# Cross attention: which tiles of the probabilities the DMA turns, and which engine makes their two halves

## The chip, the cores and the metric

One core of a Trainium2 chip. The metric is device time in microseconds (us) of one launch, the median of three runs. Engines are named as the profile names them: PE (TensorE), PEld (its weight loads), DVE (VectorE), ACT (ScalarE), POOL (GpSimd), SP (the queue that issues the DMAs).

## The reference, cut to what matters

The program is a decoder of two layers over 8 sequences of 256 rows of width 256. The change touches one of its six stages, the cross attention of the first layer:

```
q = rmsnorm((x @ Wq + bq) per head) * qn      # 16 heads of 128
k = rmsnorm((ctx @ Wk + bk) per head) * kn    # 4 key/value heads
v = ctx @ Wv + bv                             # context of 1601 rows
scores = q @ k.T / sqrt(128) + mask           # 256 x 1601 for each head
probs  = softmax(scores)
x = layernorm(x + (probs @ v) @ Wo)
```

1601 context rows are 13 tiles of up to 128 rows; the last has 65.

## The kernel before

**What is computed where.** `cross_stage` (line 647) works through 8 sequences. Each has 32 units of 128 query rows by one head; the code calls such a unit a head too, with index `n`, and two of them a pair `m`. Every product is made of f16 pairs: a number is split into a high part (its f16 cast) and a low part (number minus high part, in f16), and a product takes three passes: high by high, high by low, low by high (`PASSES`).

For a head, PE makes 128 x 1601 scores in four chunks (512, 512, 512, 65 columns; line 1004). DVE adds the mask, keeps a running extreme and writes them to `sc[n % 3]` (line 1277). ACT takes the exponential in place in two pieces (line 1144): columns 0 to `CUT` first (`exp_head`), the rest second (`exp_done`). The probabilities then have rows of queries on the partitions, but the product with `v` (`mix`, line 1042) needs context rows there, so each of the 13 tiles is turned, in one of two ways:

- **By DMA** (tiles 0 to `DT` - 1, here 0 to 7): POOL casts `sc` to f16 into `stage_hi` (`split`, line 890), then subtracts to make `stage_lo` (line 892). SP issues a transposing DMA for each (`turn_hi`, line 832; `turn_lo`, line 836) into `pT`. `stage_hi` and `stage_lo` are rings of three.
- **By PE** (tiles 8 to 12): PE transposes f32 tiles into PSUM (`turn_probs`, line 1013), four tiles in one group and the 65-row tile in another. ACT casts the high part out of PSUM (line 1127), DVE makes the low part (line 1257).

`mix` of a pair takes 13 tiles x 3 passes of 256 columns, in eight parts `x` = 0 to 7, in the order of `mix_tiles`: the tiles that PE turned come first. Where `x == first_d`, PE waits for the DMAs of both heads of the pair (lines 1036 to 1038).

**What sets the order.** Time is cut into slots; each engine runs the same list of slots, in order, and does in each what the tables say (lines 719 to 755). A sequence has slots h = 0 to 143. Head n has its scores in slots 4(n-2) to 4(n-2)+3, its exponentials in 4(n-1) and 4(n-1)+2, its split in 4n-3. Its PE transposes are in slots 4n+2 (four tiles) and 4n+3 (one tile). Pair m is mixed in slots 8(m+1) to 8(m+1)+7. Tile 0 is in part 3, so the wait for the DMAs of heads 2m and 2m+1 stands in slot 8(m+1)+3. SP issues the high turn one slot after the split in its own list, the low turn two slots after.

Other work shares these queues. Once a pair, DVE divides the output by the sum (`divide`, line 1301), ACT casts it (`output_hi`, line 1158, in slots 5 mod 8) and POOL makes its low part (`output_lo`, line 896, in slots 6 mod 8, behind the split). Once in 16 slots a query block is projected (PE slot 8 mod 16); its scaling is three POOL instructions (`scaled`, lines 872, 874, 879) in slot 15 mod 16, ahead of the split of slot 1 mod 16. SP loads a bias row block (line 825) in slot 9 mod 16. In the first four of such 16 slots it loads a piece of the next sequence's context (line 814) in slot 10 mod 16; three of the four pieces have 512 KB. Slots 120 to 143 make the keys and values of the next sequence; each key block puts the three `scaled` instructions on POOL.

The order inside a slot matters. On ACT it is: squares of a query, cast of turned probabilities (`probs_hi`), `spread_copy`, `output_hi`, then `exp`. On DVE: `probs_lo`, then `divide`, then the maxima of the slot's scores. A semaphore makes `probs_lo` wait for `probs_hi` of the same group.

POOL's own order in a slot (lines 921 to 926):

```
                if t in scaled_at:
                    scaled(scaled_at[t])
                if t in split_at:
                    split(*split_at[t])
                if t in out_lo_at:
                    output_lo(*out_lo_at[t])
```

Of the kernel before, what the change touches and what calls it, by code (L numbers as in the profile page):

```python
# [18 lines left out]
F16 = mybir.dt.float16  # L19
# [6 lines left out]
P = 128  # L26
# [620 lines left out]
def cross_stage(k, x_in, x_out, early, ctxT_in, mask_in, wq, bq, wk, bk, wv, bv, wo, qn, kn):  # L647
# [13 lines left out]
    N = NKV * HD  # L661
    DJ = 2
    DT = DJ * G
# [24 lines left out]
    sc = [s.sb(f"sc{n}", [P, E]) for n in range(3)]  # L688
    stage = s.sb("stage", [P, 6 * DT * P], F16)
    stage_hi = [stage[:, DT * P * n:DT * P * (n + 1)] for n in range(3)]  # L690
    stage_lo = [stage[:, DT * P * (3 + n):DT * P * (4 + n)] for n in range(3)]
    xT_p = [s.xT[:].rearrange("p c s -> p (c s)").bitcast(F16)[:, n * DC * S:(n + 1) * DC * S]
# [25 lines left out]

    scores_at, probs_at, exp_at, split_at, mix_at, key_at, query_at, v_at = {}, {}, {}, {}, {}, {}, {}, {}
    spread_at, weigh_at, divide_at, out_hi_at, out_lo_at, out_at = {}, {}, {}, {}, {}, {}  # L720
    raw_at, sum_at, scaled_at, kturn_at, qturn_at, xturn_at, sum_slot = {}, {}, {}, {}, {}, {}, {}
    for i in range(B):
        h = base(i)
        for n in range(HEADS):
            for j in range(SLOTS):
                scores_at[h + SLOTS * (n - 2) + j] = (i, n, j)
                if j >= DJ:
                    probs_at[h + SLOTS * n + j] = (i, n, j)
            for part in range(2):
                exp_at[h + SLOTS * (n - 1) + 2 * part] = (i, n, part)  # L730
            split_at[h + SLOTS * n - (3 if n < HEADS - 1 else 0)] = (i, n)
        for m in range(PAIRS):
# [44 lines left out]
    for x, (kind, what) in enumerate(t_order):  # L777
# [7 lines left out]
    head = lambda i, n: HEADS * i + n  # L785
    d_before = lambda i, n: 16 * (i * len(range(n % 3, HEADS, 3)) + n // 3)

# [6 lines left out]
        "of_ready", "oT_hi", "oT_ready", "y_ps", "x_biased", "ctx_hi", "ctx_ready", "c_loaded", "bn_made", "mv_made", "nmean_ready", "shift_ready"))  # L794
    turned_hi_d, turned_lo_d = ([s.sem(f"turned_{a}_d{n}") for n in range(3)] for a in ("hi", "lo"))
    mask_loaded, bq_loaded = [s.sem(f"mask_loaded{c}") for c in range(NC)], s.sem("bq_loaded")
    x_slot = [s.sem(f"x_slot{n}") for n in range(2)]

    with nc.Block() as block:
        @block.sync  # L800
        def _(sp):
# [25 lines left out]
            def turn_hi(i, n):  # L827
                m = n // 2
                if n % 2 == 0 and pair(i, m) >= 2:
                    sp.wait_ge(pv_ps, pair(i, m) - 1)  # L830
                sp.wait_ge(split_hi, head(i, n) + 1)
                sp.dma_start_transpose(pT_d[m % 2][:, 0:DT, n % 2, :], stage_hi[n % 3]).then_inc(turned_hi_d[n % 3], 16)

            def turn_lo(i, n):
                sp.wait_ge(split_lo, head(i, n) + 1)
                sp.dma_start_transpose(pT_d[n // 2 % 2][:, DT:2 * DT, n % 2, :], stage_lo[n % 3])\
                  .then_inc(turned_lo_d[n % 3], 16)

# [6 lines left out]
            for t in slots:  # L845
# [9 lines left out]
                if y < len(queries) and t in raw_at and raw_at[t] == queries[y - 1]:  # L855
                    load_bq(y)
                    y += 1
                if t - 1 in split_at:
                    turn_hi(*split_at[t - 1])
                if t - 2 in split_at:  # L860
# [6 lines left out]
        def _(pool):  # L867
# [16 lines left out]
            def split(i, n):  # L884
                p, hi, lo = sc[n % 3][:, 0:CUT], stage_hi[n % 3], stage_lo[n % 3]
                if d_before(i, n):
                    pool.wait_ge(turned_hi_d[n % 3], d_before(i, n))
                    pool.wait_ge(turned_lo_d[n % 3], d_before(i, n))
                pool.wait_ge(exp_head, head(i, n) + 1)
                pool.tensor_copy(hi, p).then_inc(split_hi, 1)  # L890
                pool.wait_ge(split_hi, head(i, n) + 1)
                pool.tensor_tensor(lo, p, hi, ALU.subtract).then_inc(split_lo, 1)  # L892

# [41 lines left out]
        def _(pe):  # L935
# [90 lines left out]
            def mix(i, m, x):  # L1026
# [8 lines left out]
                if x == first_d:  # L1035
                    for n in (2 * m, 2 * m + 1):
                        pe.wait_ge(turned_hi_d[n % 3], d_before(i, n) + 16)
                        pe.wait_ge(turned_lo_d[n % 3], d_before(i, n) + 16)
                g = m // 2 % NKV
# [49 lines left out]
        def _(act):  # L1089
# [49 lines left out]
            def exp(i, n, part):  # L1139
                act.wait_ge(nmx_ready, head(i, n) + 1)  # L1140
                if i >= 1:
                    act.wait_ge(rsum_half, pair(i - 1, n // 2) + 1)
                piece = sc[n % 3][:, 0:CUT] if part == 0 else sc[n % 3][:, CUT:E]
                act.activation(piece, piece, ACT.Exp, bias=nmx[:, n % 3:n % 3 + 1], scale=-1.0,  # L1144
                               accum_out=sums[:, n, part:part + 1]).then_inc(exp_done if part else exp_head, 1)

            def spread_copy(i, m):
                x = t_index["r", (i, m)]
                if pair(i, m) >= 2:
                    act.wait_ge(of_ready, pair(i, m) - 1)  # L1150
                act.wait_ge(t_ps, x + 1)
                act.copy(rbc[m % 2], t_bank(x)[:, 0:2 * P]).then_inc(t_act, 1)
# [21 lines left out]
            for t in slots:  # L1174
# [17 lines left out]
                if t in exp_at:  # L1192
                    exp(*exp_at[t])
                if h == 13 and i >= 1 or t == LAST - 1:
                    normalised(B - 1 if t == LAST - 1 else i - 1)
# [2009 lines left out]
```

## Time and profile before

| | us |
|---|---|
| median of three runs | 3055.55 (3055.23 to 3061.48) |
| the profiled execution | 3054.2 |
| its span in the trace | 3052.4 |
| PE busy | 2833.1 (93% of the span) |
| DVE busy | 2195.8 (72%) |
| POOL busy | 1935.2 (63%) |
| ACT busy | 1834.6 (60%) |
| DMA queue q1, share of 16 engines | 47.5% |

The profiled execution is 1.8 us longer than its span. The cross stage's probabilities are turned from 218.5 us to about 2015 us; the other five stages are not touched. An engine's share over the whole span mixes stages with different limits, so the table only says that PE is the first to look at.

### The profile page before, as it was taken

The numbers are of one execution on the slowest core, as the hardware profiler recorded it, in microseconds if no ns is written. First come the engines' busy times: TensorE is split into PE (matmuls) and PEld (weight loads), VectorE is DVE, ScalarE is ACT, GpSimd is POOL, SyncE is SP. The second block draws the span as 40 slices with busy tenths as digits, with TensorE's granted clock in tenths as the row PEclk, the third lists the DMA queues.
The fourth block names the chain that finished last, engine by engine and source line by source line (L and its number), as shares of the span: only waits on it lengthen the run. The fifth ranks groups of instructions, "written<-read, shape, count | busy, mean of one in ns | idle before, by whom it ended". The sixth has DMA issues, their size and how long they took to land. (4 is left out here: it accounts for less than half of the span.)

```text
span 3052.4 us, 64996 instructions
## 1 busy us (share of the span) xinstructions
PE 2833.1 (93%) x21844; PEld 1996.8 (65%) x21844; DVE 2195.8 (72%) x6543; ACT 1834.6 (60%) x4200; POOL 1935.2 (63%) x1844
## 2 busy tenths in 40 slices
PE   7889989999999999999999999979789999978889
PEld 6747757756756756756766766756467777755666
DVE  4567777767767777767767767745578888865656
ACT  6746646646646646546646646645477787765653
POOL 2358767768767777767767766733366666648831
PEclk9999999999999999999999999989899999989999
DMA  4017627627626727627637635652245454536600
GB/s 150 29 28 144 102 50 142 109 49 134 111 52 132 117 50 127 121 48 127 119 54 126 116 60 98 112 120 71 61 83 95 90 94 90 91 75 215 197 27 29
DMA packets 794887, 293.15 MB, mean 96 GB/s; under 512 B 720944, under 2 KB 768568, under 8 KB 794556
## 3 DMA queue, kind: packets, MB, share of 16 engines
q1 hardware_dynamic: 794558, 288.98, 47.5%
q8 instruction: 179, 2.93, 0.4%
q14 instruction: 150, 1.23, 0.1%
HBM read 100.13 MB, written 12.58 MB: 37 GB/s over the span
## 5 line engine op out<-in xcount | busy, mean ns | idle before, releaser
L1042 PE MATMUL ps<-cross_pT_sb,cross_v_sb 128*128 128x256 f16 (+1 forms) x4992 | 703.0, 273 | 4.9 <-DVE cross_pT_sb L1257 4.9
L1144 ACT ACTIVATE cross_sc_sb<-cross_sc_sb,cross_nmx_sb 128x1024 f32<-128x1024 f32 (+1 forms) x512 | 493.6, 964 | 201.4 <-DVE cross_nmx_sb L1282 199.2
L892 POOL TENSOR_TENSOR cross_stage_sb<-cross_sc_sb,cross_stage_sb 128x1024 f16<-128x1024 f32 x256 | 545.9, 2132 | 20.7
L1042 PEld LDWEIGHTS ps<-cross_pT_sb,cross_v_sb 128*128 128x128 f16 (+1 forms) x4992 | 472.5, 98 | 120.9 <-DVE cross_pT_sb L1257 6.1
L1277 DVE CUSTOM_DVE_ANT_0 cross_sc_sb<-ps,cross_mask_sb,cross_nm_sb 128x512 f32<-128x512 f32 (+1 forms) x768 | 452.1, 589 | 58.2 <-PE ps L1004 56.5
L890 POOL CAST cross_stage_sb<-cross_sc_sb 128x1024 f16<-128x1024 f32 x256 | 265.6, 1038 | 342.1 <-ACT cross_sc_sb L1144 340.5
L1257 DVE TENSOR_TENSOR cross_pT_sb<-ps,cross_pT_sb 128x512 f16<-128x512 f32 (+1 forms) x512 | 249.1, 487 | 159.5 <-ACT cross_pT_sb L1127 159.5
L1004 PE MATMUL ps<-cross_kT_lo_sb,cross_qT_hi_sb 128*128 128x512 f16 (+1 forms) x1024 | 342.5, 334 | 0.0
L1004 PE MATMUL ps<-cross_kT_hi_sb,cross_qT_lo_sb 128*128 128x512 f16 (+1 forms) x1024 | 341.4, 334 | 0.0
L1004 PE MATMUL ps<-cross_kT_hi_sb,cross_qT_hi_sb 128*128 128x512 f16 (+1 forms) x1024 | 340.6, 334 | 0.8 <-DVE cross_nm_sb L1277 0.8
L1127 ACT CAST cross_pT_sb<-ps 128x512 f16<-128x512 f32 (+1 forms) x512 | 212.7, 415 | 120.5 <-PE ps L1013 120.4
L2619 ACT ACTIVATE rotary_sc_sb<-rotary_sc_sb,rotary_nm_sb 128x128 f32<-128x128 f32 (+1 forms) x512 | 228.0, 448 | 36.1 <-DVE rotary_nm_sb L2688 34.5
L1013 PE MATMUL ps<-ident,cross_sc_sb 128*128 128x128 f32 (+1 forms) x1280 | 223.8, 273 | 10.5 <-DVE cross_v_sb L1249 9.0
L1013 PEld LDWEIGHTS ps<-ident,cross_sc_sb 128*128 128x128 f32 (+1 forms) x1280 | 159.8, 140 | 78.1 <-issue 19.8
L1277 DVE CUSTOM_DVE_ANT_0 cross_sc_sb<-ps,cross_mask_sb 128x512 f32<-128x512 f32 x256 | 176.9, 691 | 17.1 <-PE ps L1004 15.8
L874 POOL TENSOR_TENSOR cross_rr_sb<-cross_rr_sb,neg_half 128x4 f32<-128x4 f32 x168 | 174.0, 1036 | 14.0
L2422 POOL TENSOR_TENSOR rotary_rot_sb<-rotary_byc_sb,rotary_bys_sb 128x512 f32<-128x512 f32 x80 | 101.9, 1274 | 122.3 <-DVE rotary_bys_sb L2678 122.3
L2688 DVE CUSTOM_DVE_ANT_0 rotary_sc_sb<-ps,rotary_cm_sb 128x128 f32<-128x128 f32 (+1 forms) x512 | 160.0, 350 | 5.0 <-PE ps L2533 5.0
L1004 PEld LDWEIGHTS ps<-cross_kT_hi_sb,cross_qT_lo_sb 128*128 128x128 f16 x1024 | 100.8, 98 | 91.6 <-issue 1.1
L2627 ACT ACTIVATE rotary_pT_hi_sb<-ps 128x384 f16<-128x384 f32 x256 | 122.9, 480 | 62.8 <-PE ps L2542 61.0
L2693 DVE SCALAR_TENSOR_TENSOR rotary_pT_lo_sb<-ps,rotary_pT_hi_sb 128x384 f16<-128x384 f32 x256 | 141.1, 551 | 22.9 <-ACT rotary_pT_hi_sb L2627 21.2
L2542 PE MATMUL ps<-ident,rotary_sc_sb 128*128 128x128 f32 x768 | 133.5, 283 | 13.1 <-DVE rotary_pT_lo_sb L2693 12.9
(428 smaller groups left out, 7359.9 us busy)
## 6 DMA issues: line engine op xcount, KB each, us to landing
cross_bq_sb<-x_bq SPq DMA_DIRECT2D x64, 256.0 KB, 3.9
memory_c_in_sb<-ctxT SPq DMA_DIRECT2D x8, 1601.0 KB, 6.7
cross_c_in_sb<-ctxT SPq DMA_DIRECT2D x24, 512.0 KB, 5.8
memory_v_in_sb<-ctx SPq DMA_DIRECT2D x8, 1536.0 KB
cross_mask_sb<-mask SPq DMA_DIRECT2D x45, 256.0 KB, 3.1
cross_pT_sb<-cross_stage_sb SPq DMA_TRANSPOSE x512, 3.2
cross_wq_in_sb<-x_wq SPq DMA_DIRECT2D x4, 512.0 KB, 9.0
cross_wo_in_sb<-x_wo SPq DMA_DIRECT2D x4, 512.0 KB, 10.3
```

The source lines that it names most:

```text
L874: pool.tensor_tensor(rr[0:m, x % 4, :], rr[0:m, x % 4, :], k.neg_half[0:m, 0:NKV], ALU.pow)\
L890: pool.tensor_copy(hi, p).then_inc(split_hi, 1)
L892: pool.tensor_tensor(lo, p, hi, ALU.subtract).then_inc(split_lo, 1)
L1004: last = pe.matmul(out[:, 0:w], qT[u % 2][q][:, (n % G) * P:(n % G + 1) * P], kT[kk][:, g, e0:e0 + w], start=q + kk == 0, stop=q == 1)
L1013: last = pe.transpose(t_bank(x)[0:rows[e], (e % G) * P:(e % G + 1) * P], sc[n % 3][:, e * P:e * P + rows[e]], ident[:])
L1042: last = pe.matmul(ps[:, OB[m % 2], 0:2 * P], v[vv][0:rows[e], e, g * HD:(g + 1) * HD], pT(m % 2, pp, e)[0:rows[e]].rearrange("p g s -> p ...
L1127: act.copy(pT_p[m % 2][0][0:r, G * j - DT:G * j - DT + ne, n % 2, :], t_bank(x)[0:r, 0:ne * P].rearrange("p (e s) -> p e s", e=ne)).then_i ...
L1144: act.activation(piece, piece, ACT.Exp, bias=nmx[:, n % 3:n % 3 + 1], scale=-1.0, accum_out=sums[:, n, part:part + 1]).then_inc(exp_done i ...
L1257: dve.tensor_tensor(lo, t_bank(x)[0:r, 0:ne * P].rearrange("p (e s) -> p e s", e=ne), hi, ALU.subtract)\
L1277: dve.tensor_tensor_reduce(sc[n % 3][:, e0:e0 + w], s_bank(x)[:, 0:w], mask[:, e0:e0 + w], -1.0, 3.0e38 if c == 0 else nm[:, n % 3, c - 1: ...
L2619: last = act.activation(part, part, ACT.Exp, bias=nm[:, m % 5, st:st + 1], scale=-1.0, accum_out=sums[:, n, st:st + 1])
L2688: dve.tensor_tensor_reduce(sc[m % 5][:, a:b], ps[:, SCB[m % 2], a:b], cm[:, a:b], -SCALE, 3.0e38, ALU.add, ALU.min, nm[:, m % 5, st:st + 1 ...
```

## The change

Four more tiles go to the DMA (`DJ` = 3: tiles 0 to 11), and PE turns only the 65-row tile, in slot 4n+1 in place of 4n+3. The first exponential covers 1536 columns, the second 65. ACT makes `stage_hi` by a cast (`cast`, new), behind the other ACT work of slot 4n-3. POOL makes only `stage_lo`, in slot 4n-2. The rings of `stage_hi` and `stage_lo` have two places each. `mix_tiles` begins with the 65-row tile alone, so tile 0 falls into part 1 (13 x 1 // 8 = 1), and PE's wait for the DMAs stands in slot 8(m+1)+1. SP's low turn stands one slot later in its list (4n).

```diff
-    DJ = 2
+    DJ = 3
+    RING = 2
...
-    stage = s.sb("stage", [P, 6 * DT * P], F16)
-    stage_hi = [stage[:, DT * P * n:DT * P * (n + 1)] for n in range(3)]
-    stage_lo = [stage[:, DT * P * (3 + n):DT * P * (4 + n)] for n in range(3)]
+    stage = s.sb("stage", [P, 2 * RING * DT * P], F16)
+    stage_hi = [stage[:, DT * P * n:DT * P * (n + 1)] for n in range(RING)]
+    stage_lo = [stage[:, DT * P * (RING + n):DT * P * (RING + n + 1)] for n in range(RING)]
...
             for j in range(SLOTS):
                 scores_at[h + SLOTS * (n - 2) + j] = (i, n, j)
-                if j >= DJ:
-                    probs_at[h + SLOTS * n + j] = (i, n, j)
+            probs_at[h + SLOTS * n + 1] = (i, n, DJ)
             for part in range(2):
                 exp_at[h + SLOTS * (n - 1) + 2 * part] = (i, n, part)
-            split_at[h + SLOTS * n - (3 if n < HEADS - 1 else 0)] = (i, n)
+            cast_at[h + SLOTS * n - 3] = (i, n)
+            split_at[h + SLOTS * n - (2 if n < HEADS - 1 else 0)] = (i, n)
...
-    d_before = lambda i, n: 16 * (i * len(range(n % 3, HEADS, 3)) + n // 3)
+    d_before = lambda i, n: 16 * (i * (HEADS // RING) + n // RING)
...
-                sp.dma_start_transpose(pT_d[m % 2][:, 0:DT, n % 2, :], stage_hi[n % 3]).then_inc(turned_hi_d[n % 3], 16)
+                sp.dma_start_transpose(pT_d[m % 2][:, 0:DT, n % 2, :], stage_hi[n % RING]).then_inc(turned_hi_d[n % RING], 16)
...
-                if t - 1 in split_at:
-                    turn_hi(*split_at[t - 1])
+                if t - 1 in cast_at:
+                    turn_hi(*cast_at[t - 1])
                 if t - 2 in split_at:
                     turn_lo(*split_at[t - 2])
...
             def split(i, n):
-                p, hi, lo = sc[n % 3][:, 0:CUT], stage_hi[n % 3], stage_lo[n % 3]
                 if d_before(i, n):
-                    pool.wait_ge(turned_hi_d[n % 3], d_before(i, n))
-                    pool.wait_ge(turned_lo_d[n % 3], d_before(i, n))
-                pool.wait_ge(exp_head, head(i, n) + 1)
-                pool.tensor_copy(hi, p).then_inc(split_hi, 1)
+                    pool.wait_ge(turned_lo_d[n % RING], d_before(i, n))
                 pool.wait_ge(split_hi, head(i, n) + 1)
-                pool.tensor_tensor(lo, p, hi, ALU.subtract).then_inc(split_lo, 1)
+                pool.tensor_tensor(stage_lo[n % RING], sc[n % 3][:, 0:CUT], stage_hi[n % RING], ALU.subtract)\
+                    .then_inc(split_lo, 1)
...
+            def cast(i, n):
+                if d_before(i, n):
+                    act.wait_ge(turned_hi_d[n % RING], d_before(i, n))
+                if head(i, n) >= RING:
+                    act.wait_ge(split_lo, head(i, n) - RING + 1)
+                act.wait_ge(exp_head, head(i, n) + 1)
+                act.copy(stage_hi[n % RING], sc[n % 3][:, 0:CUT]).then_inc(split_hi, 1)
...
                 if t in exp_at:
                     exp(*exp_at[t])
+                if t in cast_at:
+                    cast(*cast_at[t])
```

## Rows read from the trace of the kernel before

**Rows 1.** Windows of 40 us: busy us (x instructions) by engine, PEclk, DMA share, GB/s.
```profile
280.00:320.00 40.00, 39.98 (x306) 29.07 (x304) 31.41 (x100) 26.02 (x57) 31.94 (x29) 1.00 0.76 135
...
400.00:440.00 40.00, 35.79 (x221) 21.58 (x220) 27.24 (x49) 16.85 (x33) 26.52 (x34) 1.00 0.10 21
```

**Rows 2.** Groups of instructions by line and shape: busy us, mean ns, idle before.
```profile
L1042 PE MATMUL ps<-cross_pT_sb,cross_v_sb 128*128 128x256 f16 x4608 | 660.8, 273 | 4.9 <-DVE cross_pT_sb L1257 4.9
L892 POOL TENSOR_TENSOR cross_stage_sb<-cross_sc_sb,cross_stage_sb 128x1024 f16<-128x1024 f32 x256 | 545.9, 2132 | 20.7
...
L1144 ACT ACTIVATE cross_sc_sb<-cross_sc_sb,cross_nmx_sb 128x1024 f32<-128x1024 f32 x256 | 294.3, 1149 | 201.4 <-DVE cross_nmx_sb L1282 199.2
...
L1144 ACT ACTIVATE cross_sc_sb<-cross_sc_sb,cross_nmx_sb 128x577 f32<-128x577 f32 x256 | 199.4, 779 | 0.0
...
L1127 ACT CAST cross_pT_sb<-ps 128x512 f16<-128x512 f32 x256 | 148.4, 580 | 120.2 <-PE ps L1013 120.2
...
L896 POOL TENSOR_TENSOR cross_oT_lo_sb<-cross_oT_sb,cross_oT_hi_sb 128x256 f16<-128x256 f32 x128 | 86.2, 674 | 53.2 <-ACT cross_oT_hi_sb L1158 53.2
...
L1257 DVE TENSOR_TENSOR cross_pT_sb<-ps,cross_pT_sb 65x128 f16<-65x128 f32 x256 | 72.1, 282 | 14.2 <-ACT cross_pT_sb L1127 14.2
...
L1127 ACT CAST cross_pT_sb<-ps 65x128 f16<-65x128 f32 x256 | 64.3, 251 | 0.2 <-PE ps L1013 0.2
...
L1158 ACT CAST cross_oT_hi_sb<-cross_oT_sb 128x256 f16<-128x256 f32 x128 | 50.8, 397 | 24.5 <-DVE cross_oT_sb L1301 24.2
...
L1172 ACT CAST cross_ctx_hi_sb<-cross_c_in_sb 128x1024 f16<-128x1024 f32 x21 | 21.8, 1038 | 0.0
```

**Rows 3.** Timeline, PE and its weight loads: start us, us, engine, line, what.
```profile
319.74 0.82 PE L1042 MATMUL ps<-cross_pT_sb,cross_v_sb 128*128 128x256 f16 x6
...
321.59 0.47 PEld L1013 LDWEIGHTS ps<-ident,cross_sc_sb 128*128 128x128 f32 x4
...
322.03 0.32 PEld L1042 LDWEIGHTS ps<-cross_pT_sb,cross_v_sb 128*128 128x128 f16 x3
...
342.10 0.82 PE L1042 MATMUL ps<-cross_pT_sb,cross_v_sb 128*128 128x256 f16 x6
```

**Rows 4.** Timeline across engines, 325 to 338 us, two split heads in succession.
```profile
325.53 1.15 ACT L1144 ACTIVATE cross_sc_sb<-cross_sc_sb,cross_nmx_sb 128x1024 f32<-128x1024 f32 x1
...
326.45 0.42 DVE L1301 TENSOR_TENSOR cross_oT_sb<-ps,cross_spread_sb 128x256 f32<-128x256 f32 x1
...
328.05 2.13 POOL L892 TENSOR_TENSOR cross_stage_sb<-cross_sc_sb,cross_stage_sb 128x1024 f16<-128x1024 f32 x1
...
330.89 0.23 POOL L872 TENSOR_SCALAR cross_rr_sb<-cross_msq_sb 128x4 f32<-128x4 f32 x1
...
333.31 1.04 POOL L890 CAST cross_stage_sb<-cross_sc_sb 128x1024 f16<-128x1024 f32 x1
...
334.42 2.13 POOL L892 TENSOR_TENSOR cross_stage_sb<-cross_sc_sb,cross_stage_sb 128x1024 f16<-128x1024 f32 x1
...
336.58 1.23 SPq L836 DMA_TRANSPOSE cross_pT_sb<-cross_stage_sb  x1
```

**Rows 5.** Line 836, the transposing DMA of the low part, all 256.
```profile
L836 SPq DMA_TRANSPOSE cross_pT_sb<-cross_stage_sb x256: 1231/1234/3857, 220.7 to 2012.2; - x128
...
DMA to landing us min/median/max: 3.0/3.2/7.6
```

**Rows 6.** Timeline of the SP queue and PE where a context load is issued.
```profile
251.60 1.74 SPq L836 DMA_TRANSPOSE cross_pT_sb<-cross_stage_sb  x1
...
252.33 0.82 PE L1042 MATMUL ps<-cross_pT_sb,cross_v_sb 128*128 128x256 f16 x6
...
253.38 0.60 SPq L825 DMA_DIRECT2D cross_bq_sb<-x_bq  x1
...
254.03 0.44 SPq L814 DMA_DIRECT2D cross_c_in_sb<-ctxT  x1
...
256.48 2.83 SPq L836 DMA_TRANSPOSE cross_pT_sb<-cross_stage_sb  x1
```

More of the change, by code:

```diff
@@ L717, in cross_stage @@
     V_SLOTS = (-14, -12, -11, -10, -9, -7, -5, -3, -1, 1, 3, 5, 7)
-    scores_at, probs_at, exp_at, split_at, mix_at, key_at, query_at, v_at = {}, {}, {}, {}, {}, {}, {}, {}
+    scores_at, probs_at, exp_at, cast_at, split_at, mix_at, key_at, query_at, v_at = {}, {}, {}, {}, {}, {}, {}, {}, {}
     spread_at, weigh_at, divide_at, out_hi_at, out_lo_at, out_at = {}, {}, {}, {}, {}, {}
@@ L794, in cross_stage @@
         "of_ready", "oT_hi", "oT_ready", "y_ps", "x_biased", "ctx_hi", "ctx_ready", "c_loaded", "bn_made", "mv_made", "nmean_ready", "shift_ready"))
-    turned_hi_d, turned_lo_d = ([s.sem(f"turned_{a}_d{n}") for n in range(3)] for a in ("hi", "lo"))
+    turned_hi_d, turned_lo_d = ([s.sem(f"turned_{a}_d{n}") for n in range(RING)] for a in ("hi", "lo"))
     mask_loaded, bq_loaded = [s.sem(f"mask_loaded{c}") for c in range(NC)], s.sem("bq_loaded")
@@ L831, in turn_hi @@
                 sp.wait_ge(split_hi, head(i, n) + 1)
-                sp.dma_start_transpose(pT_d[m % 2][:, 0:DT, n % 2, :], stage_hi[n % 3]).then_inc(turned_hi_d[n % 3], 16)
+                sp.dma_start_transpose(pT_d[m % 2][:, 0:DT, n % 2, :], stage_hi[n % RING]).then_inc(turned_hi_d[n % RING], 16)
             def turn_lo(i, n):
                 sp.wait_ge(split_lo, head(i, n) + 1)
-                sp.dma_start_transpose(pT_d[n // 2 % 2][:, DT:2 * DT, n % 2, :], stage_lo[n % 3])\
-                  .then_inc(turned_lo_d[n % 3], 16)
+                sp.dma_start_transpose(pT_d[n // 2 % 2][:, DT:2 * DT, n % 2, :], stage_lo[n % RING])\
+                  .then_inc(turned_lo_d[n % RING], 16)
             def store(i):
@@ L1036, in mix @@
                     for n in (2 * m, 2 * m + 1):
-                        pe.wait_ge(turned_hi_d[n % 3], d_before(i, n) + 16)
-                        pe.wait_ge(turned_lo_d[n % 3], d_before(i, n) + 16)
+                        pe.wait_ge(turned_hi_d[n % RING], d_before(i, n) + 16)
+                        pe.wait_ge(turned_lo_d[n % RING], d_before(i, n) + 16)
                 g = m // 2 % NKV
```

## The prediction, written before the changed kernel ran

> **What bounds the kernel now.** I read five views in this order: busy time in stretches of 40 us, the groups of instructions by shape, the timeline of PE, the timeline of all engines around one pair of heads, and the SP queue. In the steady part of a sequence PE is busy 39.98 of 40 us at full granted clock, DVE 31.4, POOL 31.9, ACT 26.0, and the DMA share is 0.76 [rows 1]. The mixing matmuls have 4.9 us of idle time before them in the whole run [rows 2]. So nothing is late for PE there: PE sets the pace. Where keys and values are made (400 to 440 us) PE is busy only 35.8 of 40. The mix part of slot 9 mod 16 starts at 319.74 and again at 342.10 [rows 3]: 16 slots, four heads, take 22.36 us. Below, a cycle is such 16 slots; a sequence has 8, the kernel 64.
>
> **What PE saves.** From the first weight load of the four-tile group to that of what follows is 322.03 - 321.59 = 0.44 us [rows 3]. It goes once a head: 1.76 us a cycle, 64 x 1.76 = 113 us. The last head of each sequence has it where PE isn't the bound; I take off 8 x 0.44 = 3, so 110. If PE stayed the bound, the cycle would be 20.6 us. The 65-row transpose stays, two slots sooner; it needs the second exponential, which now follows the cast on ACT.
>
> **The loads of the others.**
> - DVE loses the four-tile subtraction of each head; DVE wasn't the bound before either.
> - POOL loses the cast (1.04) and its subtraction grows. 128x1024 takes 2.13, 128x256 0.67 [rows 2], so 1.90 ns a column: 1536 columns take 3.10 (bounds: 2.13 if columns were free, 3.20 in proportion). About as busy as before.
> - ACT: the exponentials grow at (1149 - 779) / 447 = 0.83 ns a column [rows 2], so 1.15 becomes 1.57, and 0.78 becomes 0.35; the 128x512 cast (0.58) goes. The new cast of 1536 columns: line 1172 is the same form, 1.04 for 1024 [rows 2]; with 0.83 ns a column 1.47 (bounds 1.04 and 1.56). Sum: 0.42 - 0.43 - 0.58 + 1.47 = +0.88 a head. ACT had 26.0 in 40, 14.5 a cycle; now 18.1 of 20.6. Not the bound by load, but with little idle time left.
> - SP and DMA: an 8-tile turn keeps SP for 1.23 us and lands 3.2 after its start [rows 5], 1.97 after its end. For 12 tiles I take 1.85 of issue and 3.8 to landing (bounds: 3.0, no growth, and 4.8, all in proportion). Eight turns a cycle are 14.8 us of 20.6: they fit by themselves.
>
> By load alone the change gains. It loses by latency, in two chains.
>
> **Chain one, through POOL.** Take the two heads of rows 4: D, whose first exponential is in slot 12 mod 16, and A behind it. PE needs A's low turn in the pair's DMA wait. Before: D's exponential starts 325.53, its subtraction 328.05, then `output_lo`, the three `scaled` instructions from 330.89, A's cast 333.31, A's subtraction 334.42, the turn is issued at 336.58 [rows 4] and lands at 339.8. Slot 9 starts at 342.10 [rows 3]: 2.3 us to spare even at the new place of the wait (slot 11, the old place, is later still). After:
> - D's exponential: +0.42.
> - From its end to the subtraction there were 1.37 us, POOL's cast in them. Now ACT first casts the 65-row tile (0.25), because the new slot of that tile (4n+1) is the slot of the next head's cast. In the slots 13 and 5 mod 16 `output_hi` stands there too. It waits for DVE's division (0.42 [rows 4]), which waits for DVE's `probs_lo` (0.28), which waits for that 65-row cast; `output_hi` itself is 0.40 [rows 2]. 0.25 + 0.28 + 0.42 + 0.40 + 1.47 and some 0.2 of handing over are 3.0: +1.65.
> - D's subtraction: +0.97. `output_lo` and `scaled` stay behind it.
> - A's cast on POOL goes: 334.42 - 333.31 = -1.11. A's cast on ACT is done before POOL is free.
> - A's subtraction: +0.97. Its turn: +0.62.
>
> Sum +3.5. The spare 2.3 shrinks by three PE groups of 0.44 that lie between slot 12 and the next slot 9 (-1.3) and grows by 0.2, since DVE has one `probs_lo` less ahead of D's maximum. 2.3 - 1.3 + 0.2 = 1.2, so PE stands 3.5 - 1.2 = 2.3 us in each cycle. This feeds on itself only once: the chain starts behind the stall. 64 x 2.3 = 147 us, against 110 saved: +37.
>
> **Chain two, through SP.** In slot 9 SP loads a bias block, behind the low turn of head B (slot 8), and in 3 cycles of a sequence 512 KB of context in slot 10. Before: B's turn is issued at 251.60, slot 9 starts at 252.33, the bias at 253.38, the context at 254.03, then C's turns, of which the low one keeps SP for 2.83 us from 256.48 [rows 6]: the DMA engines are full. It lands at about 256.48 + 2.83 + 1.97 = 261.3, 9.0 after slot 9. Its new deadline is slot 17, 9.5 after slot 9 at the new pace. B's chain has the same growth up to its turn (0.42 + 1.65 + 0.97), so SP is free for the bias at about 3.2 + 1.85 = 5.0 after slot 9, not 1.05: the loads come 4.0 later, and C's two turns take 0.62 longer each. It lands 14.2 after slot 9: 4.7 late. In the cycles without a context load the same sum stays under chain one's. The stalls of slots 9 and 17 cover each other (a stall in one moves the start of the other's chain), so only the larger counts: 4.7 in place of 2.3, +2.4 in 7 x 3 = 21 cycles: +50 us.
>
> **Sum.** 3054.2 (the profiled execution; the median of the runs shown is 1.4 higher) - 110 + 147 + 50 = 3141 us. What is moved at no cost: `turn_hi` comes out of ACT's cast, sooner or later by under 1 us, covered by the low turn behind it; the ring of two makes ACT wait for the high turn of two heads ago, landed some 4 us before (if not, it is what chain two ends in); the 65-row tile two slots sooner waits up to 0.7 us for the second exponential in slots 1 mod 16, inside the same stall.
>
> The row gives 256 KB in 1.23 us of issue. The Trainium skill ("DMA: Bandwidth & Descriptors", Latency and other measured facts) has 261 GB/s as the effective rate of a transposing DMA; this trace has 262144 bytes / 1.23 us = 213 GB/s. By the page, as an estimate, 12 tiles would take 1.5, the stall would be 0.35 less in each cycle and the sum 64 x 0.35 = 22 lower, about 3119. The measured rate decides. The same page's Rules for kernel authors want a DMA issued early and waited for late; this change issues the low turn later and waits two slots sooner, and that speaks against it.
>
> **Rivals.**
> 1. *Faster: the chains keep within their slack.* Place: the wait of slot 9. For it: the growth rests on one order on ACT (65-row cast, DVE, `output_hi`, cast); the slack of 2.3 is measured. Against: five of its six terms are durations of rows. If chain one grows by less than 1.2 nothing is left of the stall: 3054 - 110 = 2944. It decides at a growth of 1.2 + 1.76 = 3.0: below that a cycle is shorter than now. With half of the stall and no chain two: 2944 + 74 = 3018.
> 2. *Only chain one.* DMA engines drain the loads beside the turns: 3054 + 37 = 3091. Against: the 2.83 us issue.
> 3. *Turns in proportion.* Data flows only once all is issued: landing 4.8, one more us in each cycle: 3141 + 64 = 3205. For it: all turns of the trace have 8 tiles, so none shows the growth.
> 4. *No change.* The stall eats just the saving, as rival 1 at its turning point: 3054. That the change doesn't turn twelve tiles by DMA I hold for out of the question by the diff.
>
> **Chances.** Forecast (3105 to 3175) 0.42; rival 2 0.19; rival 3 0.09; rival 1 0.24, most of it between 2980 and 3045; rival 4 0.06. No change means within 0.2%, 6 us, about what a measurement of this kernel can tell. So slower 0.70, same 0.06, faster 0.24. The range leaves out the fastest tenth (rival 1 at its full size) and the slowest (beyond rival 3's): 3000 to 3195. The cases that end slower have 3080 to 3195 for themselves.
>
> **What would show it.** In the steady stretches PE is busy well under 40 of 40 and its idle time stands before line 1042's mixing matmuls, put down to a DMA or a POOL subtraction, about 2 us once in a cycle; a cycle is near 22.9, and near 25 where the context is loaded. Subtractions take 3.10, casts 1.47, issues 1.85, landings 3.8. POOL isn't idle between D's subtraction and A's. I am wrong if PE stays at 39.9 of 40 (then the cycle is 20.6), if the stall lies in slot 1 and not in 9, or if the idle time is put down to ACT's exponentials, which would make ACT the bound.

## The result, and the profile after

The changed kernel takes 3251.16 us (median of 4 runs, 3249.78 to 3266.34), the kernel before 3056.12 on the same chip: a ratio of 1.0645, 95% interval 1.0616 to 1.0674. It is slower, as forecast, but by 195 us and not by 87; the time lies 56 us above the end of the range (3195) and 76 above the forecast's own band (3105 to 3175). Below, versions are compared by their ratios to the kernel before, each taken on one chip; a hundredth is 30.6 us.

The page of the profile after, section 1:

```profile
span 3249.0 us, 62175 instructions
## 1 busy us (share of the span) xinstructions
PE 2816.4 (87%) x20820; PEld 1865.4 (57%) x20820; DVE 2051.2 (63%) x6287; ACT 2040.7 (63%) x4200; POOL 1919.0 (59%) x1588
```

No engine is full any more. The windows of the steady part, which answer to [rows 1]:

```profile
280.00:320.00 40.00, 34.33 (x237) 22.16 (x236) 22.01 (x74) 26.33 (x47) 25.90 (x15) 0.96 0.85 158
320.00:360.00 40.00, 34.68 (x241) 22.53 (x240) 21.44 (x73) 25.80 (x49) 25.57 (x17) 0.96 0.83 137
```

PE is busy 34.3 of 40 where it was 39.98 [rows 1], and ACT is no fuller than POOL: this is a chain of waits, not an engine at its load. PE's granted clock fell as well, to a mean of 0.96 of 2.4 GHz in both windows from 1.00 before; what that alone costs no run separates. On the page PE's busy time is 17 us lower than before (2816.4 against 2833.1) and not 110. The view of waits says which (engine, line waited at, who released it; us in total, times, longest):

```profile
POOL cross_stage_sb L889 <- ACT cross_stage_sb L1151: 575.8, 170, 10.0
...
DVE cross_pT_sb L1265 <- ACT cross_pT_sb L1125: 239.0, 247, 5.3
...
PEld ps L1056 <- POOL cross_oT_lo_sb L894: 182.6, 100, 2.8
PE ps L1056 <- POOL cross_oT_lo_sb L894: 134.8, 94, 2.5
...
PEld ps L1040 <- issue: 61.2, 58, 3.5
...
PE ps L1040 <- DMA cross_pT_sb<-cross_stage_sb: 49.1, 34, 3.3
```

Line 1040 is the mixing matmul (1042 before), the wait that the prediction was built on: a DMA makes it wait 49 us. The large wait is another: the output product (line 1056) for `output_lo` (line 894), in 100 of the 128 pairs of heads. The groups by shape that answer to [rows 2]:

```profile
L889 POOL TENSOR_TENSOR cross_stage_sb<-cross_sc_sb,cross_stage_sb 128x1536 f16<-128x1536 f32 x256 | 795.0, 3106 | 575.8 <-ACT cross_stage_sb L1151 575.8
...
L1142 ACT ACTIVATE cross_sc_sb<-cross_sc_sb,cross_nmx_sb 128x1536 f32<-128x1536 f32 x256 | 401.8, 1569 | 76.0 <-DVE cross_nmx_sb L1290 76.0
L1151 ACT CAST cross_stage_sb<-cross_sc_sb 128x1536 f16<-128x1536 f32 x256 | 376.0, 1469 | 0.5 <-POOL cross_stage_sb L889 0.2 <-issue 0.2
```

The subtraction takes 3.11 us (forecast 3.10), the exponential 1.57 (1.57), ACT's cast 1.47 (1.47). The low turn, line 837, which answers to [rows 5]; the numbers behind x256 are minimum, median and maximum in ns:

```profile
L837 SPq DMA_TRANSPOSE cross_pT_sb<-cross_stage_sb x256: 1272/1438/4424, 221.4 to 2207.3; - x128
...
DMA to landing us min/median/max: 3.6/3.9/7.3
```

Twelve tiles keep SP for 1.44 us and not 1.85, and land after 3.9. One pair of heads in the timeline after, across engines, to be held against [rows 4]:

```profile
318.72 1.58 ACT L1142 ACTIVATE cross_sc_sb<-cross_sc_sb,cross_nmx_sb 128x1536 f32<-128x1536 f32 x1
...
320.29 0.25 ACT L1125 CAST cross_pT_sb<-ps 65x128 f16<-65x128 f32 x1
320.57 0.29 DVE L1265 TENSOR_TENSOR cross_pT_sb<-ps,cross_pT_sb 65x128 f16<-65x128 f32 x1 [0.69 <-ACT cross_pT_sb L1125]
320.78 0.41 DVE L1309 TENSOR_TENSOR cross_oT_sb<-ps,cross_spread_sb 128x256 f32<-128x256 f32 x1
...
321.28 0.41 ACT L1164 CAST cross_oT_hi_sb<-cross_oT_sb 128x256 f16<-128x256 f32 x1 [0.74 <-DVE cross_oT_sb L1309]
321.59 1.47 ACT L1151 CAST cross_stage_sb<-cross_sc_sb 128x1536 f16<-128x1536 f32 x1
...
323.20 3.10 POOL L889 TENSOR_TENSOR cross_stage_sb<-cross_sc_sb,cross_stage_sb 128x1536 f16<-128x1536 f32 x1 [4.21 <-ACT cross_stage_sb L1151]
...
326.26 0.67 POOL L894 TENSOR_TENSOR cross_oT_lo_sb<-cross_oT_sb,cross_oT_hi_sb 128x256 f16<-128x256 f32 x1
...
326.99 0.28 PE L1056 MATMUL ps<-cross_wo_hi_sb,cross_oT_hi_sb 128*128 128x256 f16 x1 [1.86 <-POOL cross_oT_lo_sb L894]
```

The chain from the exponential over the 65-row cast, `probs_lo`, the division and `output_hi` to the cast and the subtraction is the prediction's. But the engine that stands at its end is PE, at the output product, 0.06 us after `output_lo` ends. The same place before the change, for two pairs in succession:

```profile
318.99 0.68 POOL L896 TENSOR_TENSOR cross_oT_lo_sb<-cross_oT_sb,cross_oT_hi_sb 128x256 f16<-128x256 f32 x1
...
321.04 0.27 PE L1058 MATMUL ps<-cross_wo_hi_sb,cross_oT_hi_sb 128*128 128x256 f16 x1
...
330.14 0.67 POOL L896 TENSOR_TENSOR cross_oT_lo_sb<-cross_oT_sb,cross_oT_hi_sb 128x256 f16<-128x256 f32 x1
...
331.36 0.27 PE L1058 MATMUL ps<-cross_wo_hi_sb,cross_oT_hi_sb 128*128 128x256 f16 x1
```

In the second pair `output_lo` ended at 330.81 and its reader began at 331.36: 0.55 us to spare, less 0.22 for its weight load, so 0.3. In the first it ended at 319.67, and the reader began at 321.04: 1.4 us less 0.2, so 1.2. The two values alternate through a sequence; only its last three pairs have 1 to 5 us. Against a growth of the chain by 0.42 + 1.65 + 0.97 = 3.0 us (in the timelines 2.9, from the start of the exponential to the end of `output_lo`) both are too little, so the wait comes in 100 of the 128 pairs, mostly twice in a cycle and not once.

### The profile page after: what moved, and what is told of

Its sections match the earlier page's. It is cut to its first block and busy times, and to the rows that moved or that the text cites. A ratio compares the mean times of both kernels' runs of the same rounds, so it can differ in the third digit from the quotient of the medians.

```text
span 3249.0 us, 62175 instructions
## 1 busy us (share of the span) xinstructions
PE 2816.4 (87%) x20820; PEld 1865.4 (57%) x20820; DVE 2051.2 (63%) x6287; ACT 2040.7 (63%) x4200; POOL 1919.0 (59%) x1588
## 5 line engine op out<-in xcount | busy, mean ns | idle before, releaser
L889 POOL TENSOR_TENSOR cross_stage_sb<-cross_sc_sb,cross_stage_sb 128x1536 f16<-128x1536 f32 x256 | 795.0, 3106 | 575.8 <-ACT cross_stage_sb L1151 575.8
L1040 PE MATMUL ps<-cross_pT_sb,cross_v_sb 128*128 128x256 f16 (+1 forms) x4992 | 715.8, 277 | 49.3 <-DMA cross_pT_sb<-cross_stage_sb 49.1
L1142 ACT ACTIVATE cross_sc_sb<-cross_sc_sb,cross_nmx_sb 128x1536 f32<-128x1536 f32 (+1 forms) x512 | 490.3, 958 | 76.0 <-DVE cross_nmx_sb L1290 76.0
L1151 ACT CAST cross_stage_sb<-cross_sc_sb 128x1536 f16<-128x1536 f32 x256 | 376.0, 1469 | 0.5 <-POOL cross_stage_sb L889 0.2
L1265 DVE TENSOR_TENSOR cross_pT_sb<-ps,cross_pT_sb 65x128 f16<-65x128 f32 x256 | 73.4, 287 | 239.0 <-ACT cross_pT_sb L1125 239.0
L1056 PE MATMUL ps<-cross_wo_hi_sb,cross_oT_hi_sb 128*128 128x256 f16 x256 | 73.5, 287 | 134.8 <-POOL cross_oT_lo_sb L894 134.8
L1101 ACT ACTIVATE cross_qT_hi_sb<-ps,cross_qk_w_sb 128x512 f16<-128x512 f32 x64 | 43.9, 686 | 185.0 <-PE ps L977 184.9
L1158 ACT COPY cross_spread_sb<-ps 128x256 f32<-128x256 f32 x128 | 47.6, 372 | 166.5 <-PE ps L1020 166.5
```

The source lines that it names most:

```text
L889: pool.tensor_tensor(stage_lo[n % RING], sc[n % 3][:, 0:CUT], stage_hi[n % RING], ALU.subtract)\
L1040: last = pe.matmul(ps[:, OB[m % 2], 0:2 * P], v[vv][0:rows[e], e, g * HD:(g + 1) * HD], pT(m % 2, pp, e)[0:rows[e]].rearrange("p g s -> p ...
L1151: act.copy(stage_hi[n % RING], sc[n % 3][:, 0:CUT]).then_inc(split_hi, 1)
```

## The experiments

**First theory:** the output chain, once a pair. **Rival:** the prediction's, a late low turn once a cycle. The first two runs cut the output chain in two ways, the third in both, and one puts a part of the change into the kernel before.

`output_lo` ahead of the subtraction in POOL's slot:

```diff
+                if t in out_lo_at:
+                    output_lo(*out_lo_at[t])
                 if t in split_at:
                     split(*split_at[t])
-                if t in out_lo_at:
-                    output_lo(*out_lo_at[t])
```

> Only POOL's order inside a slot is turned round: output_lo (0.67 us) stands ahead of the subtraction of slot 6 mod 8, not behind it. Theory 1 (PE's output product waits for output_lo, which waits behind the longer, later subtraction of the even head, twice in a cycle of 16 slots): these waits (134.8 us of PE's and 182.6 of PEld's idle time in the changed kernel) go; what stays is the wait for the low turn in slots 1 and 9 mod 16, so 3090 to 3150 us. Rival 2 (the turns' landings are what holds PE, and the wait at the output only hides it): 3220 to 3251. Rival 3 (ACT is full): 3200 or more, with idle time of PE before L1011, which waits for the exponentials.

Measured: 3186.87 us, 1.0416 (1.0399 to 1.0434): 70 us less than after. Of the waits at line 1056 2.3 us are left; PE waits 86 us for DMAs at line 1040, where it was 49.

The output product three slots later:

```diff
-            out_at[h + 8 * m + (25 if last < 0 else 21 if last == 0 else 20)] = (i, m)
+            out_at[h + 8 * m + (28 if last < 0 else 21 if last == 0 else 20)] = (i, m)
```

> Only PE's output product of a pair stands three slots later (8m+28 in place of 8m+25, the last two pairs of a sequence as they were). Three slots are some 3.5 to 4 us, the wait is 2 to 2.5 us. Theory 1: the wait before L1056 goes, 3090 to 3150 us, as with output_lo moved. Rival 2: 3220 to 3251. Rival 3: 3200 or more.

Measured: 3179.49, 1.0390 (1.0372 to 1.0407), 78 us less.

Both edits together:

> Both: output_lo ahead of the subtraction, and the output product three slots later. Theory 1: no more than either alone, 3090 to 3150 us, since each removes the same wait; nearly all idle time of PE then stands before L1040 and is put down to the DMA. If the two add up (each alone leaves 50 us or more), the wait has two causes.

Measured: 3163.82, 1.0335 (1.0302 to 1.0369), 95 us less. All three times lie above the 3090 to 3150 expected of the first theory, e1 and e2 below the 3220 to 3251 of the rival, and both edits together give some 17 us more than the better one alone, where no more was expected. So the output chain is a cause, worth 95 us of the loss, but behind it other waits stand at once. The waits of this version:

```profile
PEld ps L1040 <- issue: 129.2, 128, 4.5
PE ps L1040 <- DMA cross_pT_sb<-cross_stage_sb: 99.3, 57, 4.3
PEld ps L977 <- POOL cross_xo_sb L880: 51.4, 39, 4.3
PEld ps L977 <- POOL cross_xb_sb L880: 49.7, 37, 3.2
```

Here is the late low turn of the prediction (line 1040), and one more reader of POOL's queue: the turns of the next queries (line 977) wait for `scaled`, which stands behind a subtraction too.

The kernel before, with ACT making the high part of its eight tiles and POOL only subtracting:

```diff
             def split(i, n):
-                pool.tensor_copy(hi, p).then_inc(split_hi, 1)
...
+            def cast(i, n):
+                if d_before(i, n):
+                    act.wait_ge(turned_hi_d[n % 3], d_before(i, n))
...
+                act.wait_ge(exp_head, head(i, n) + 1)
+                act.copy(stage_hi[n % 3], sc[n % 3][:, 0:CUT]).then_inc(split_hi, 1)
```

> One part of the change alone, on the kernel before: ACT casts the high part (8 tiles, 128x1024, 1.04 us, behind the other ACT work of slot 4n-3), POOL only subtracts; the tiles, rings of three and the slots of all else are those of before. Theory 1: the chain from D's first exponential to output_lo grows by some 0.25 us, which the 0.3 us of slack at the output just covers: 3050 to 3075 us. Rival 3 (what ACT takes over is what costs): 3100 us or more.

Measured: 3137.20, 1.0255 (1.0236 to 1.0274): 78 us slower than before. My expectation missed, and the time lies where the rival had it, that what ACT takes over is what costs. Its waits (lines are one or two lower here):

```profile
PEld ps L1039 <- DVE cross_pT_sb L1264: 76.2, 114, 2.1
PE ps L1039 <- DVE cross_pT_sb L1264: 62.2, 114, 2.0
```

The cast stands ahead of the second exponential, on which the tiles that PE turns depend. That wait belongs to the four-tile path, which the change takes away, so the 78 us can't be carried over to it: this run shows that 1.04 us more at that place of ACT's queue are not free in the kernel before, and leaves open what the cast costs in the change.

**The other readers of the two queues.** From the version with both edits on:

```diff
-            lags = (1, 3, 7, 11) if u or i else (1, 2, 2, 4)
+            lags = (1, 3, 5, 11) if u or i else (1, 2, 2, 4)
```

> On e12_both: the three scaled instructions of a query stand in slot 13 mod 16, ahead of D's subtraction, in place of slot 15 behind it. They fall into POOL's wait for ACT's cast, so A's subtraction starts up to 2.5 us sooner. If chain one of the prediction holds what is left, the wait before L1040 (129 us of PEld's) loses its share in slots 9 mod 16 and the wait of L977 for L880 its query part: 3090 to 3135 us. If the DMA engines are the limit: no change, 3150 to 3175. If ACT is: no change either, with more idle time before L1011.

Measured: 3123.37, 1.0207 (1.0186 to 1.0228), a further 39 us off, inside the expected range. The waits at line 977 fell to 20 + 18 us on the weight loads; the wait for DMAs at line 1040, which was expected to shrink too, stayed (100.5 us after 99.3).

ACT's cast first in its slot:

```diff
+                if t in cast_at:
+                    cast(*cast_at[t])
...
-                if t in cast_at:
-                    cast(*cast_at[t])
```

> On e12_both: the cast of the high part stands first in its slot on ACT, ahead of the 65-row cast and output_hi. ACT does the same work. Each head's subtraction starts some 1.2 us sooner in slots 5 mod 8, 0.2 to 0.9 in the others. Latency (theory 1): 3080 to 3130 us. ACT's load (rival 3): within 10 us of 3164. The DMA engines' load: the same, 3150 to 3175.

Measured: 3353.68, 1.0974 (1.0944 to 1.1003), 195 us slower than without it. Missed by far. Its waits:

```profile
POOL cross_oT_lo_sb L894 <- ACT cross_oT_hi_sb L1164: 557.5, 113, 6.7
DVE cross_pT_sb L1265 <- ACT cross_pT_sb L1125: 422.6, 256, 3.4
PEld ps L1040 <- DVE cross_pT_sb L1265: 118.0, 97, 2.1
```

The 65-row cast and `output_hi` now stand behind the long cast on ACT, and DVE and POOL wait for them: 423 and 558 us, from 202 and 315 without this edit. Of the two orders the one that the change chose is the better.

The mix two slots later, and for the last two pairs of a sequence what follows it too:

```diff
-                mix_at[h + PARTS * (m + 1) + x] = (i, m, x)
+                mix_at[h + PARTS * (m + 1) + x + 2] = (i, m, x)
...
-            divide_at[h + 8 * m + (21 if last < 0 else 17 if last == 0 else 16)] = (i, m)
+            divide_at[h + 8 * m + (21 if last < 0 else 19 if last == 0 else 18)] = (i, m)
```

> On e12_both: the whole mix of a pair stands two slots later, so PE's wait for the turns stands in slot 8(m+1)+3, where it stood in the kernel before; what follows the last two pairs of a sequence stands two slots later too. No engine has less to do. Latency (theory 1): two slots are 2.3 to 2.6 us, which covers most of each wait before L1040: 3040 to 3090 us. Load of ACT or of the DMA engines: above 3130.

Measured: 3169.69, 1.0371 (1.0344 to 1.0398), where 3040 to 3090 was expected: no gain, and the 11 us that it is slower lie within the two intervals. The waits for DMAs at line 1040 fell (from 99 to 32 us), but those at line 977 for `scaled` rose to 76 + 71 on the weight loads, from 51 + 50.

All three together:

> e3, e4 and e5 together, on e12_both: the same work on every engine as in the changed kernel, in another order. If only latency made it slow, PE is busy over 39 of 40 us in the steady stretches and the 110 us that PE saves appear: 2945 to 3000 us, faster than the kernel before. If ACT (18.1 of 20.6 us a cycle by my sum) or the DMA engines are the bound: 3040 to 3110, with PE's idle time before L1011 (ACT) or L1040 (DMA).

Measured: 3301.01, 1.0797 (1.0774 to 1.0820). The cast at the head of the slot outweighs the rest; missed.

**The place of the 65-row tile.** The change alone, with that tile back at its old slot:

```diff
-            probs_at[h + SLOTS * n + 1] = (i, n, DJ)
+            probs_at[h + SLOTS * n + 3] = (i, n, DJ)
```

> The changed kernel with one part undone: the 65-row tile that PE turns stands in slot 4n+3 again, not 4n+1. No engine has more or less to do. Theory 2, which e4 and e5 brought: ACT, DVE and POOL form a chain from head to head, because in slot 4n+1 ACT's cast of that tile stands behind the first exponential of the next head, DVE's low part waits for it, and the division and the maxima of the next scores stand behind that on DVE. Undone, at least 0.25 + 0.29 us a head leave the chain to output_lo in slots 5 mod 8: 128 x 0.54 = 69 us, so 3150 to 3190. If that place costs nothing (theory 1 as it was, durations alone): 3235 to 3260.

Measured: 3178.65, 1.0394 (1.0368 to 1.0420): one character gives 77 us back. The waits at line 1056 for `output_lo` fall from 182.6 us on the weight loads to 33.1, since in the new order the 65-row cast and DVE's `probs_lo` no longer stand between the exponential and the cast. PE now waits 144 us at line 1040 for that same tile, which the mix takes first.

The same in the version with the queries scaled sooner, then also with the mix two slots later (the edits shown above), then with `output_lo` behind the subtraction again (the output product stays three slots later):

> e3_scaled_sooner with the PE tile in slot 4n+3. Theory 2: DVE's wait for L1125 (230 us) goes, the maxima and so the next exponential come sooner, the wait before L1040 shrinks but stays: 3070 to 3105 us. If the coupling through the 65-row tile costs nothing: 3115 to 3130.

> u2 with the mix two slots later, as in e5. In e5 this gained nothing, by theory 2 because the chain through DVE took the place of the wait for the turns. With that chain cut, it should gain what the turns still cost: 3000 to 3060 us. If DMA or ACT are at their limit, no gain: within 15 us of u2.

> u3 with output_lo behind the subtraction again (e1 taken back), the output product still three slots later. In e3 POOL stood 294 us waiting for ACT's output_hi ahead of a subtraction. Theory 2: the subtraction of slots 6 mod 8 no longer waits for it: 2970 to 3040 us, under u3 by 10 to 40. If PE is already the bound in u3: the same as u3.

Measured, in this order: 3126.62 (1.0214, 1.0192 to 1.0236), no gain over 1.0207; 3097.81 (1.0131, 1.0109 to 1.0154), 25 us less; 3099.24 (1.0135, 1.0107 to 1.0162), the same. All three end above their expectations: something that I had not named held them.

**How often the subtraction counts.** The change, with POOL subtracting 1024 of the 1536 columns; the low parts of tiles 8 to 11 are left out:

```diff
-                pool.tensor_tensor(stage_lo[n % RING], sc[n % 3][:, 0:CUT], stage_hi[n % RING], ALU.subtract)\
-                    .then_inc(split_lo, 1)
+                pool.tensor_tensor(stage_lo[n % RING][:, 0:8 * P], sc[n % 3][:, 0:8 * P], stage_hi[n % RING][:, 0:8 * P],
+                                   ALU.subtract).then_inc(split_lo, 1)
```

> The changed kernel, whose subtraction covers 1024 of the 1536 columns (the low parts of tiles 8 to 11 are left out and stay zero; the turns still move 12 tiles). It takes 2.13 in place of 3.11 us. If each pair of heads pays the chain exponential, cast, subtraction, output_lo, output product in full, 128 x 0.97 = 124 us go: 3115 to 3150 us. If the stall were paid once in a cycle only, as the prediction had it: 64 x 0.97 = 62, so 3185 to 3200. If ACT or the DMA engines set the pace: 3235 to 3255.

Measured: 3146.24, 1.0276 (1.0244 to 1.0307), 113 us less. A subtraction is 3.106 - 2.133 = 0.97 us shorter: once a pair, 128 times, that are 124 us. But the time alone doesn't put the prediction's wait out, as the expectation has it with 64 x 0.97 = 62: chain one of the prediction has two subtractions in a cycle, and 64 x 2 x 0.97 are 124 as well. The waits of this version tell the two apart (its lines 1042 and 1058 are 1040 and 1056 of the change):

```profile
PEld ps L1058 <- POOL cross_oT_lo_sb L894: 86.5, 88, 2.1
...
PE ps L1042 <- DMA cross_pT_sb<-cross_stage_sb: 57.2, 36, 3.5
...
PE ps L1058 <- POOL cross_oT_lo_sb L894: 43.9, 84, 1.8
```

What fell are the waits of the output product, from 182.6 to 86.5 us on the weight loads and from 134.8 to 43.9 on the matmuls. The waits for DMAs did not fall (49.1 in the change, 57.2 here).

**The context load.** The change, each context load cut to 64 columns a chunk, the other columns of the later sequences left out:

```diff
-                sp.dma_start(c_in[:, :, 0:w], one(ctxT_in, i).rearrange("(c p) e -> p c e", p=P)[:, :, e0:e0 + w])\
+                sp.dma_start(c_in[:, :, 0:64], one(ctxT_in, i).rearrange("(c p) e -> p c e", p=P)[:, :, e0:e0 + 64])\
```

> The changed kernel, whose context load of the later sequences moves 64 columns of each chunk (the other context columns are zero: left out). Chain two of the prediction (the load stands in front of the turns, +50 us): 3195 to 3205. If the wait for output_lo covers it, as the 49 us before L1040 in the changed kernel suggest: 3205 to 3240.

> u4 with the same cut of the context load. In u4 the DMA share is 0.86 to 0.98 in the steady stretches and PE waits 55 us before L1040. If the loads of the context are what still holds the turns: 3030 to 3065 us. If the rest is the coupling of ACT and DVE: 3085 to 3100.

> u4 with the four pieces of the context loaded, cast and subtracted in every second cycle of a sequence in place of the first four; the same work. If the DMA engines are short only where three loads meet the turns, half of what s3 gains comes: 3060 to 3085 us. If each load costs what it costs wherever it stands: 3090 to 3105. Under 3050, and so faster than the kernel before, only if PE is the bound again.

Measured: in the change 3230.48 (1.0563, 1.0538 to 1.0588), 25 us less; in the last version above 3091.76 (1.0095, 1.0067 to 1.0123), 12 us less, hardly clear of the noise and far from the 3030 to 3065 expected if the loads held it. The whole load, but issued every second cycle (`h % 16 == 10` becomes `h % 32 == 10`, its casts moved along), gives 3114.36 (1.0191, 1.0163 to 1.0219), slower by 17, outside every range expected of it; why wasn't followed up.

**What held the last versions.** In the version of 3099 us the timeline shows DVE's sum of a pair's two denominators beside POOL's subtraction:

```profile
343.67 3.10 POOL L889 TENSOR_TENSOR cross_stage_sb<-cross_sc_sb,cross_stage_sb 128x1536 f16<-128x1536 f32 x1 [2.25 <-ACT cross_stage_sb L1151]
344.66 2.13 DVE L1298 TENSOR_TENSOR cross_rsum_sb<-cross_sums_sb 128x2 f32<-128x2 f32 x1
...
356.19 3.10 POOL L889 TENSOR_TENSOR cross_stage_sb<-cross_sc_sb,cross_stage_sb 128x1536 f16<-128x1536 f32 x1
357.21 2.09 DVE L1298 TENSOR_TENSOR cross_rsum_sb<-cross_sums_sb 128x2 f32<-128x2 f32 x1
```

An addition of two columns lasts 2.1 us and ends at 346.79 and 359.30, POOL's subtraction at 346.77 and 359.29. The view by source line of the same version:

```profile
L1298 DVE TENSOR_TENSOR cross_rsum_sb<-cross_sums_sb x128: 150/2040/2993, 228.2 to 2043.9; 128x2 f32<-128x2 f32 x128
```

The median is 2040 ns; it was 476 before the change, and in the change itself 160. In this trace 96 of the 128 additions take over 0.3 us, and each of the 96 ends within 0.03 us of the end of a POOL instruction. So DVE seemed to wait out a subtraction, with its maxima behind it. One line tells, a reduction over one input for the addition of two:

```diff
-                dve.tensor_tensor(rsum[:, m % 2, :], sums[:, 2 * m:2 * m + 2, 0], sums[:, 2 * m:2 * m + 2, 1], ALU.add)\
+                dve.tensor_reduce(rsum[:, m % 2, :], sums[:, 2 * m:2 * m + 2, :], AX_X, ALU.add)\
```

> u4 (3099.2) with one line changed: the two denominators of a head are summed by a reduction over one input, in place of an addition of two inputs in SBUF. In u4 that addition has a median of 2040 ns of 128, in the kernel before 476, and it ends as GpSimd's subtraction ends. If VectorE's addition of two SBUF inputs waits for GpSimd's subtraction to end, and this wait is on the way that sets the end, the reduction takes some 0.15 to 0.3 us, VectorE gets 128 x some 1.7 us = 218 us of time back, and a part of it shows: 3000 to 3070. If the wait is there but beside the way (VectorE has idle time behind it), the instruction gets short and the time stays, 3085 to 3105. If the length is no matter of the two inputs, the reduction is as long as the addition, about 2 us, and the time stays too.

Measured: 3073.53 (10 runs, 3067.90 to 3087.53), 1.0046 (1.0029 to 1.0063): 27 us less, 3.5 above the expected range. The same view of this version:

```profile
L1298 DVE TENSOR_REDUCE cross_rsum_sb<-cross_sums_sb x128: 141/157/159, 232.4 to 2034.5; 128x2 f32<-128x4 f32 x128
```

At most 159 ns, and 127 of the 128 run wholly inside a POOL instruction, the subtractions as long as before: the wait came with the addition of two inputs, and 27 of the 168 us that DVE got back were on the way. Windows of this version:

```profile
240.00:280.00 40.00, 32.57 (x217) 22.59 (x215) 20.40 (x71) 26.67 (x48) 27.25 (x16) 0.87 0.93 168
...
360.00:400.00 40.00, 39.99 (x295) 27.67 (x294) 27.17 (x89) 32.69 (x60) 29.57 (x18) 1.00 0.99 174
```

From 360 to 400 us PE is full again, with the cycle that the prediction gave for a PE that sets the pace. Its spreads, one a pair, in the timeline:

```profile
367.64 0.40 PE L1020 MATMUL ps<-ident,cross_rsum_sb 128*128 128x128 f32 x2
...
388.42 0.40 PE L1020 MATMUL ps<-ident,cross_rsum_sb 128*128 128x128 f32 x2
```

Two pairs take 20.78 us (forecast 20.6, before 22.36 [rows 3]). A part of what is missing is lost earlier, where contexts are loaded. SP's queue and PE there:

```profile
236.95 0.44 SPq L815 DMA_DIRECT2D cross_c_in_sb<-ctxT  x1
237.44 3.79 SPq L833 DMA_TRANSPOSE cross_pT_sb<-cross_stage_sb  x1
241.27 4.00 SPq L837 DMA_TRANSPOSE cross_pT_sb<-cross_stage_sb  x1
...
248.28 1.44 PE L1040 MATMUL ps<-cross_pT_sb,cross_v_sb 128*128 128x256 f16 x6 [4.43 <-DMA cross_pT_sb<-cross_stage_sb]
```

Two turns behind a load take 3.8 and 4.0 us in place of 1.4, and PE stands 4.43 us for a landing; the mean granted clock of the window is 0.87 of 2.4 GHz, against 1.00 from 360 to 400 us. That is chain two of the prediction. The last run cuts the load in this version (the same edit, the same columns left out):

> The version with the one-input sum (3073.5), but each context load brings only 64 of its columns per chunk; the other columns of the context of the later sequences are left out (zeros). In the trace of that version a load (512 KB, 24 of them) is followed by turns of 3.79 and 4.00 us of issue where 1.42 is usual, and PE waits 4.43 and 3.00 us for the landing. If the loads are what is left, the turns behind them go back to 1.4 to 2 us, the two waits go, and 24 x some 1.5 to 3 us = 36 to 72 us come back: 3000 to 3040, below the kernel before. If this run goes as the same cut did while VectorE still waited for GpSimd (8 us less), it gives 3060 to 3070, and what is left is not the loads but the length of the chain from the scores to the landing, with DMA engines that the turns alone fill.

Measured: 3047.93, 0.9953 (0.9938 to 0.9968), 28 us less, between the two expectations: the loads cost here 28 us, in the change 25, and 12 while DVE waited for POOL; the three differ by no more than their intervals allow. As it leaves a part of the context out, it is no kernel to use. No whole version of the change beats the kernel before; the best is 1.0046.

## Why the prediction was off

- *PE saves 0.44 a head, 110 us:* right where PE is the bound, 20.78 us in the one cycle shown against 20.6. No version shows all of it.
- *The loads:* right, to 0.01 us a piece. SP's issue was off, 1.44 in place of 1.85. With 393,216 bytes in 1.44 us the rate is 273 GB/s, not the 213 of eight tiles. The Trainium skill ("DMA: Bandwidth & Descriptors", Latency and other measured facts) has 261 GB/s as the effective rate of a transposing DMA; the trace comes nearer to that. The shorter issue made the result better than forecast, not worse.
- *It loses by latency, through ACT's new queue and POOL:* right. The terms of chain one up to the end of the subtraction stand in the timeline after.
- **The step that failed is the end of chain one.** I wrote that "`output_lo` and `scaled` stay behind it" and followed only the low turn, with 1.2 us to spare once in a cycle: 147 us. The readers of the two things that I passed by have less to spare. That of `output_lo` has 0.3 us in one pair and 1.2 in the next, and the two stalls of a cycle don't cover each other: PE waits there in 100 of 128 pairs, 182.6 us on the weight loads, and 49 us for the low turn that I had made the whole stall. Removed, this wait gives 95 us. `scaled` has another reader, worth 39 once the first is gone. Of the signs that I named, PE stands well under 40 of 40, but its idle time stands ahead of the output product and not ahead of the mix.
- *The 65-row tile two slots sooner, inside the same stall:* wrong. It was in my chain as 0.25 + 0.28, but priced in the wrong stall; put back, it gives 77 us. These gains overlap (95, 77, 39) and don't add up.
- *Chain two, 50 us:* the mechanism is there, the size is 25 in the change. Without the loads the wait for DMAs fell from 49 to 21 us, and that for `output_lo` rose from 183 to 203: PE stood for another reader at that time.
- Of the rivals, the faster one looked at the wrong reader: the slack that decides was 0.3 and 1.2, not 2.3. Rival 3 fell, the turns are far from proportion (3.9 us to landing, not 4.8).

What stays open: of the 307 us between 3251 and the 2944 that the saving alone would give (3054 - 110), the measured edits take 183 and the context loads another 28. The other 96 weren't separated, nor was the part of PE's lower clock in any of these. Some of it lies in the first cycles of a sequence, where PE is busy only 35.8 of 40 from 280 to 320 us even with the short loads.

## What to carry to other kernels

When an operation on an in-order queue gets longer or moves, list everything that stands behind it on that queue, and for each its first reader and the time between them before the change; what the growth exceeds this time by, times how often it comes, is a first estimate of the price. Take the reader with the least to spare, not the one of the tensor that was changed. An engine at its full load hides how many other chains have nearly no slack: here six came up one behind another, and 110 us of saved PE work could not pay for them.

## What the hardware did that I had not expected

An addition on DVE of two SBUF inputs, 2 columns wide, took up to 2.99 us while POOL's subtraction ran and ended with it, within 0.02 us in both places shown; a reduction of the same four numbers from one input took at most 0.16 us beside the same work. The trace agrees with the Trainium skill ("SBUF — State Buffer", Who interferes with whom): a DVE instruction with two SBUF inputs contends with a GpSimd instruction that reads SBUF, the one that comes second is blocked until the other ends, and a `tensor_reduce` on this chip never contends. Before the change the same addition had a median of 0.48 us and in the change 0.16, so this wait explains nothing of the 195 us; it is the later version that lined it up with a 3.1 us subtraction that made it a cost.
